# Attention kernel: value sums of a unit's last step placed in the next unit, and at most two runs of sums per step

## The diff under test

The value sums of a unit's last step no longer stand at its end: they are made in slots 1 and 3 of the next unit's first step. The waits between scores, exponentials and sums now run across units (a unit's first two scores wait for the exponentials of two slots before as well). Each step's sums come in two runs instead of up to three: a step with two pieces of sums has one in each run, as before, and a step with three pieces (7 of 20 steps in a unit) has the first two in its first run, in slot 1, and nothing in slot 2. The lists of pieces become one table that holds the same slots; pieces that share a slot are now sorted by the fraction behind the slot and then by the table's order, so that two pairs stand the other way round: in slot 71 the transpose of the row maxima (MT) comes ahead of the q/k piece, and in slot 76 a pooling maximum (PM) comes ahead of the group mean (GM).

```diff
-OUT_PARTS = 3
-OUT_FIRST = [(), (), (0,), (1, 2)]
-OUT_OTHER = [(), (0,), (1,), (2,)]
...
-FRONT_L0 = (
-    every(10.5, 1, [("XN0", r) for r in range(K)]) + [(11, ("PN", 0))]
-    + every(18, 2, [("F", k) for k in range(CHUNKS)]) + [(21, ("A", 0)), (21, ("A", 1)), (22, ("DYN", 0))]
-    + every(40, 3, [("Y", 0), ("Y", 1)])
-    + every(46, 1.7, [("O", n) for n in range(8)])
-    + every(49, 2, [("ST", 1, k) for k in range(CHUNKS)])
-    + [(60, ("GM", 1)), (64, ("GV", 1))] + every(65.5, 1, [("XN1", b) for b in range(BANDS)])
-)
...
-    middle = every(first + SPLIT_LAG, gap, [("QM", g, k) for k in range(CHUNKS)]) if g == 1 else []
-    return every(first, gap, [("QK", g, k) for k in range(CHUNKS)]) + middle
...
-MAX_FIRST, MAX_LAST = 10, 67
-norm = lambda b: every((4 * BAND_END[b] + 4) % N_EXP, 0.7, [("NP" if BAND_END[b] == N_STEPS else "N", b, n) for n in range(N_PARTS)])
...
+PLAN = {
+    0: {"NP": [4, 4.7, 5.4, 6.1, 6.8, 7.5], "P2": [11, 14], "XN0": [10.5, 11.5, 12.5], "PN": [11], "F": [18, 20, 22, 24, 26, 28],
+        "A": [21, 21], "DYN": [22], "COPY": [20], "N0": [28, 28.7, 29.4, 30.1, 30.8, 31.5], "Y": [40, 43],
+        "O": [46, 47.7, 49.4, 51.1, 52.8, 54.5, 56.2, 57.9], "ST1": [49, 51, 53, 55, 57, 59],
+        "N1": [60, 60.7, 61.4, 62.1, 62.8, 63.5], "GM1": [60], "GV1": [64], "XN1": [65.5, 66.5, 67.5],
+        "QK0": [66.5, 68.9, 71.3, 73.7, 76.1, 78.5], "PLACE": [67], "MT": [71]},
+    1: {"NP": [4, 4.7, 5.4, 6.1, 6.8, 7.5], "V": [0, 2, 4, 6, 8], "N0": [28, 28.7, 29.4, 30.1, 30.8, 31.5],
+        "QK1": [36, 42.1, 48.2, 54.3, 60.4, 66.5], "QM": [40, 46.1, 52.2, 58.3, 64.4, 70.5], "P0": [38, 40],
+        "N1": [60, 60.7, 61.4, 62.1, 62.8, 63.5], "ST0": [64.5, 65, 65.5, 66, 66.5, 67], "PLACE": [67], "P1": [69, 71],
+        "PM": [70, 73, 76], "MT": [71], "GM0": [76], "GV0": [78]},
+}
+MAX_AT = {g: [(N_MAX * (n - 9) // 57 - N_MAX * (n - 10) // 57 if 10 <= n < 67 else 0) for n in range(N_EXP)] for g in (0, 1)}
+OUT_AT = {g: [(2, 3) if n in (0, *BAND_END) else (1, 3) for n in range(N_STEPS)] for g in (0, 1)}
...
+def pieces_of(g, kinds):
+
+    made = []
+    for kind in PLAN[g]:
+        if kind not in kinds:
+            continue
+        for n, slot in enumerate(PLAN[g][kind]):
...
+            made.append((int(slot), slot, piece))
+    made.sort(key=lambda p: p[1])
+    return [(slot, piece) for slot, _, piece in made]
...
-FULL_0 = COPY + FRONT_L0 + qk_front(0, 66.5, 2.4) + norm(0) + norm(1) + [(MT_SLOT, ("MT", 1))]
-FULL_1 = norm(2) + v_front(0, 0, 2) + qk_front(1, 36, 6.1) + norm(0) + P_01[:2] + norm(1) + P_01[2:] + [(MT_SLOT, ("MT", 0))]
...
 PHASES = {
-    ("open", 0): by_slot(STATS_EARLY + FULL_0),
-    ("body", 1): by_slot(FULL_1 + STATS_0 + PM_0),
-    ("body", 0): by_slot(norm(2) + P_2 + FULL_0),
-    ("close", 1): by_slot(FULL_1),
-    ("close", 0): by_slot(LAST_0),
-    ("last", 1): by_slot(LAST_1),
+    ("open", 0): by_slot(stats_first() + pieces_of(0, L0_PIECES + LIVE + ("COPY",))),
+    ("body", 1): pieces_of(1, tuple(PLAN[1])),
+    ("body", 0): pieces_of(0, tuple(PLAN[0])),
+    ("close", 1): pieces_of(1, V_FIRST + LIVE + ("NP", "P0", "P1")),
+    ("close", 0): pieces_of(0, LIVE + ("NP", "P2", "COPY")),
+    ("last", 1): pieces_of(1, ("NP", "N0", "N1", "P0", "P1")) + [(END, ("N", BANDS - 1, n)) for n in range(N_PARTS)] + [(END, ("P", BANDS - 1, n)) for n in range(2)],
 }
...
+def max_steps_at(g, slot):
+
+    done = sum(MAX_AT[g][:slot])
+    return range(done, done + MAX_AT[g][slot])
...
                 n = HG * s + j
                 if n == 0:
                     pe.wait_ge(s_mrow, 16 * 2 * (u + 1))
-                if n >= 2:
+                if N_EXP * u + n >= 2:
                     pe.wait_ge(s_ex, N_EXP * u + n - 1)
...
-            def output_step(u, s, g, odd, thirds=range(OUT_PARTS)):
-
-                if not thirds:
-                    return
+            def output_step(u, s, g, odd, run, runs):
+
                 kind, b, blocks, side = STEPS[s]
                 first_of_band = s == 0 or STEPS[s - 1][1] != b
                 last_of_band = s + 1 == N_STEPS or STEPS[s + 1][1] != b
-                if 0 in thirds:
+                if run == 0:
                     pe.wait_ge(s_ex, N_EXP * u + HG * (s + 1))
                     if first_of_band:
                         pe.wait_ge(s_left, START + BANDS * u + b)
-                if 0 in thirds and g == 0 and s == len(PAIR_STEPS):
+                if run == 0 and g == 0 and s == len(PAIR_STEPS):
...
                 for n, (bank, c0, cnt, at, kc) in enumerate(todo):
-                    if n * (OUT_PARTS - 1) // (len(todo) - 1) not in thirds:
+                    if n * runs // len(todo) != run:
                         continue
...
-                if OUT_PARTS - 1 in thirds:
+                if run == runs - 1:
                     last.then_inc(s_pv, 1)
...
             def phase(part, it, a, g, odd):
                         slot = HG * s + j
                         score_step(u, s, j, g)
                         if part != "last":
-                            for n in max_steps_at(slot):
+                            for n in max_steps_at(g, slot):
                                 max_step(u + 1, n, 1 - g)
                         for p in pieces_at(part, g, slot):
                             piece(p, part, it, a, g)
                         if s > 0:
-                            output_step(u, s - 1, g, odd, OUT_FIRST[j] if s - 1 in (0, *BAND_END) else OUT_OTHER[j])
-                output_step(u, N_STEPS - 1, g, odd)
+                            runs = OUT_AT[g][s - 1]
+                            for n in range(len(runs)):
+                                if runs[n] == j:
+                                    output_step(u, s - 1, g, odd, n, len(runs))
+                        elif part != "open":
+                            runs = OUT_AT[1 - g][N_STEPS - 1]
+                            for n in range(len(runs)):
+                                if runs[n] == j:
+                                    output_step(u - 1, N_STEPS - 1, 1 - g, odd if g == 1 else 1 - odd, n, len(runs))
+                if part == "last":
+                    output_step(u, N_STEPS - 1, g, odd, 0, 1)
                 for p in pieces_at(part, g, END):
                     piece(p, part, it, a, g)
...
-                if j == 0:
-                    act.wait_ge(s_pv, START + N_STEPS * u + max(s - 1, 0))
+                if j == 0 and N_STEPS * u + s >= 2:
+                    act.wait_ge(s_pv, START + N_STEPS * u + s - 1)
                 act.wait_ge(s_sc, START + N_EXP * u + n + 1)
                 nc.scalar.activation(probs[s % 2][:, j, 0:w], score[n % 2][:, 0:w], ACT.Exp).then_inc(s_ex, 1)
...
-                        n = misc("first" if part == "open" else part, it, ("QK", 1, CHUNKS - 1))
+                        before = [("QK", 1, CHUNKS - 1), ("V", 0, V_STEPS - 1)]
+                        if part == "open":
+                            n = max(misc("first", it, p) for p in before)
+                        else:
+                            n = max(misc(part, it, p) for p in before)
                         dve.wait_ge(s_full, n)
```

More of the change, by code:

```diff
@@ L173, in v_front @@
[L173 to L180, removed]
-    middle = every(first + SPLIT_LAG, gap, [("QM", g, k) for k in range(CHUNKS)]) if g == 1 else []
-    return every(first, gap, [("QK", g, k) for k in range(CHUNKS)]) + middle
-N_PARTS = 6
-MT_SLOT = 71
-MAX_FIRST, MAX_LAST = 10, 67
-norm = lambda b: every((4 * BAND_END[b] + 4) % N_EXP, 0.7, [("NP" if BAND_END[b] == N_STEPS else "N", b, n) for n in range(N_PARTS)])
@@ L192 @@
-P_01 = [(38, ("P", 0, 0)), (40, ("P", 0, 1)), (69, ("P", 1, 0)), (71, ("P", 1, 1))]
-P_2 = [(11, ("P", 2, 0)), (14, ("P", 2, 1))]
-COPY = [(20, ("COPY", 0))]
-FRONT_EARLY = (("ST", 0), ("GM", 0), ("GV", 0))
-by_slot = lambda pieces: sorted(pieces, key=lambda p: p[0])
-FULL_0 = COPY + FRONT_L0 + qk_front(0, 66.5, 2.4) + norm(0) + norm(1) + [(MT_SLOT, ("MT", 1))]
-FULL_1 = norm(2) + v_front(0, 0, 2) + qk_front(1, 36, 6.1) + norm(0) + P_01[:2] + norm(1) + P_01[2:] + [(MT_SLOT, ("MT", 0))]
-LAST_0 = P_2 + COPY + norm(2) + norm(0) + norm(1) + [(MT_SLOT, ("MT", 1))]
@@ L200 @@
-LAST_1 = norm(2) + norm(0) + norm(1) + P_01 + [(END, ("N", 2, n)) for n in range(N_PARTS)] + [(END, p) for _, p in P_2]
-PHASES = {
-    ("open", 0): by_slot(STATS_EARLY + FULL_0),
-    ("body", 1): by_slot(FULL_1 + STATS_0 + PM_0),
-    ("body", 0): by_slot(norm(2) + P_2 + FULL_0),
-    ("close", 1): by_slot(FULL_1),
-    ("close", 0): by_slot(LAST_0),
-    ("last", 1): by_slot(LAST_1),
-}
-FIRST = ([p for _, p in by_slot(STATS_EARLY + FRONT_L0)] + [("READY", 0)] + [("QK", 0, k) for k in range(CHUNKS)]
-         + [("V", 0, k) for k in range(V_STEPS)] + [("MT", 0)] + [p for _, p in by_slot(qk_front(1, 0, SPLIT_LAG))])
+N_PARTS = 6
@@ new lines @@
+PLAN = {
[9 rows of a table added]
+}
+MAX_AT = {g: [(N_MAX * (n - 9) // 57 - N_MAX * (n - 10) // 57 if 10 <= n < 67 else 0) for n in range(N_EXP)] for g in (0, 1)}
```

(49 more changed lines are left out.)

## What the kernel has to compute

```python
x = x + L0_conv(_gn(x), ...)      # dynamic 3x3 convolution between two 1x1 convolutions
x = x + L1_conv(_gn(x), ...)      # window attention, below
...
WIN = 8; HEADS = 8; d = C // heads          # 16 channels a head, 6x6 windows of 64 tokens
qkv = xf @ w_qkv.T + b_qkv
q, k, v = _chunk(...)                       # (B, heads, nh, nw, 64, 16)
k9 = concatenate 3x3 neighbouring windows of k   # 576 keys a window
v9 = concatenate 3x3 neighbouring windows of v
attn = einsum('bhxyqd,bhxykd->bhxyqk', q * scale, k9)
attn = where(valid neighbour, attn, -1e9)
attn = softmax(attn, axis=-1)
out = einsum('bhxyqk,bhxykd->bhxyqd', attn, v9)
out = out @ w_proj.T + b_proj
```

## Baseline

| | |
|---|---|
| time, median of 3 | 5548.02 us (5544.24 to 5550.66) |
| profiled execution: its time, its span | 5562.85 us, 5561.1 us |
| TensorE (PE) busy | 5055.2 us, 91% |
| VectorE (DVE) busy | 3877.7 us, 70% |
| ScalarE (ACT) busy | 3297.1 us, 59% |
| chain that ended last, shares | PE 68%, DVE 13%, sync queue (SPq) 8%, ACT 4%, DMA 3%, issue 2%, POOL 1% |
| granted TensorE clock | 0.969 |

### Profiler output for the unedited kernel

One profiled execution on the slowest core, in us unless ns is written; L12 is line 12 of the kernel. 1 busy time (PEld: TensorE's weight loads), 2 busy tenths in 40 slices (PEclk: granted clock), 3 DMA queues, 4 the chain that ended last, 5 costly groups with the idle time before them and its releaser, 6 DMA issues.

```text
span 5561.1 us, 124599 instructions
## 1 busy us (share of the span) xinstructions
PE 5055.2 (91%) x50182; PEld 2268.4 (41%) x50182; DVE 3877.7 (70%) x8391; ACT 3297.1 (59%) x6689; POOL 1154.4 (21%) x1484
## 2 busy tenths in 40 slices
PE   6899899999999999999999999989999999999898
PEld 2344444444444444444444444444444444444443
DVE  4576776676776767767767667777677777676774
ACT  1566665666655566655656565666566665666665
POOL 1221121221222212212112122222121122221120
PEclk9999999999999999999999999999999999999999
DMA  2234324234232343332432423433324423334322
GB/s 57 42 61 76 69 52 72 42 70 76 53 68 47 61 76 64 57 58 51 76 70 53 73 43 66 76 60 60 58 51 76 76 53 67 51 58 76 69 43 41
DMA packets 185392, 340.39 MB, mean 61 GB/s; under 512 B 69376, under 2 KB 119168, under 8 KB 180720
## 3 DMA queue, kind: packets, MB, share of 16 engines
q1 hardware_dynamic: 184816, 332.42, 33.1%
HBM read 38.85 MB, written 37.75 MB: 14 GB/s over the span
## 4 chain that ended last, share of the span: by engine, by line
PE 68%; DVE 13%; SPq 8%; ACT 4%; DMA 3%; issue 2%; POOL 1%; DVEq 0%; POOLq 0%; ACTq 0%
PE score L630 17%; PE misc L630 16%; PE mxp L630 16%; PE acc_a L630 12%; DVE max_pair L1049 7%; PE acc_b L630 6%; SPq L454 4%; SPq L455 4%; DMA k_rows<-split_h 3%; ACT split_h L859 2%; DVE rest L1014 1%; DVE turned L1068 1%; ACT probs L893 1%; DVE att L1078 1%; ACT rest L864 1%
## 5 line engine op out<-in xcount | busy, mean ns | idle before, releaser
L893 ACT ACTIVATE probs<-score 128x512 f32<-128x512 f32 (+2 forms) x5120 | 2609.6, 532 | 1491.7 <-PE score L630 1461.1
L1049 DVE TENSOR_REDUCE max_pair<-mxp 128x1 f32<-128x384 f32 (+1 forms) x3840 | 2022.8, 574 | 820.9 <-PE mxp L630 810.8
L630 PE MATMUL score<-q_rows,k_rows 104*128 104x256 bf16 (+3 forms) x9216 | 1831.7, 276 | 63.0 <-ACT probs L893 51.8
L630 PE MATMUL mxp<-k_rows,q_rows 96*128 96x384 bf16 (+3 forms) x10752 | 1612.1, 281 | 195.7 <-DMA k_rows<-split_h 115.6
L630 PEld LDWEIGHTS score<-q_rows,k_rows 104*128 104x128 bf16 x9216 | 688.6, 99 | 1360.8 <-ACT probs L893 660.2
L630 PE MATMUL acc_a<-probs,v_tok 128*17 128x256 f32 (+4 forms) x15360 | 1077.3, 351 | 8.8
L630 PEld LDWEIGHTS mxp<-k_rows,q_rows 96*128 96x128 bf16 (+1 forms) x10752 | 671.5, 106 | 616.8 <-DVE max_pair L1049 224.9
L577 POOL TENSOR_TENSOR split_l<-rest,split_m 128x384 bf16<-128x384 f32 x384 | 350.9, 914 | 833.8 <-DVE split_m L1017 434.7
L630 PE MATMUL acc_b<-probs,v_tok 128*17 128x256 f32 (+2 forms) x8704 | 503.7, 303 | 0.0
L1049 DVE TENSOR_REDUCE max_side<-mxp 128x2 f32<-128x384 f32 (+1 forms) x768 | 369.5, 506 | 188.8 <-PE mxp L630 188.7
L630 PEld LDWEIGHTS acc_a<-probs,v_tok 128*17 128x17 f32 x15360 | 263.1, 96 | 500.2 <-issue 354.5
(11 more groups left out here) (78 smaller groups left out, 3145.2 us busy)
## 6 DMA issues: line engine op xcount, KB each, us to landing
q_rows<-split_h SPq DMA_DIRECT2D x768, 72.0 KB, 2.5
k_rows<-split_h SPq DMA_DIRECT2D x768, 72.0 KB, 2.6
x_in<-in_x SPq DMA_DIRECT2D x32, 1152.0 KB, 6.7
k_rows<-split_m SPq DMA_DIRECT2D x512, 72.0 KB, 2.6
q_rows<-split_m SPq DMA_DIRECT2D x512, 72.0 KB, 2.5
out<-x_old SPq DMA_DIRECT2D x96, 384.0 KB, 2.8
v_tok<-v_tok SPq DMA_DIRECT2D x256, 102.0 KB, 5.1
k_rows<-split_l SPq DMA_DIRECT2D x256, 72.0 KB, 2.6
```

The lines of the kernel that those rows point to most:

```text
L630: return nc.tensor.matmul(o, lhsT, rhs, start=start, stop=stop, skip_group_check=True)
L893: nc.scalar.activation(probs[s % 2][:, j, 0:w], score[n % 2][:, 0:w], ACT.Exp).then_inc(s_ex, 1)
L1049: nc.vector.tensor_reduce(dst, src, AX.X, ALU.max, negate=True).then_inc(s_mr, 1)
```

## Timing with the edit

The kernel needs nearly the same time, 0.31% less.

| | before | after |
|---|---|---|
| time, median of 20 runs | 5544.30 us | 5526.67 us (5511.48 to 5554.15) |
| ratio, 95% interval | | 0.9969 (0.9955 to 0.9983) |
| span of the profiled execution, granted clock | 5561.1 us, 0.969 | 5546.0 us, 0.965 |

The change makes the kernel 0.3% faster, as forecast (5523 us, range 5485 to 5556). The two profiled executions are among the longer ones of their kernels (5562.85 us before, 5547.82 us after), so what is summed from traces need not equal the difference of the medians.

A forecast was written before the change was run, and what follows sets the result against it. TensorE, 91% busy, was taken to bound the kernel except at seams between units. About 0 from the move and 25 us, about half of 49 us, from fewer runs of sums gave 5523 us, range 5485 to 5556.

The forecast's parts named there:

- 25 us saved by merging: Seven steps of each unit lose a run of sums: 49 us saved on TensorE, about half reaching the end.
- 0 for the move: At the seam, last sums fill waits for exponentials, at most 51.8 us, returned as waiting for k rows: about 0.
- 0.11 us a run: Sums of 192 columns take 0.45 us start to start before a score, 0.34 us before further sums.
- the discount to half: Of the 49 us saved by fewer runs of sums, about half, 25 us, was expected to reach the end.
- VectorE's 13% of the chain: The chain hangs on VectorE for 13% of the span, one reason that only about half of 49 us arrives.
- runs near the seam whose saving would go into the wait for the rows: A run saved near the seam only lengthens the wait for k rows; no separate size given.
- scores that would wait longer: Slots without sums leave scores waiting for exponentials more often; at 0.5 us per unit over the saving, about 5580 us.
- the loading at one seam: k rows start loading with the old unit's last score, at 2716.31, and land at about 2726.4; the move leaves this unchanged.

## Review

### Why the prediction was right in its time and wrong in two of its terms

**The main cause.** The gain is that of the merged runs of value sums (two runs a step in place of up to three), less a loss from the move of the last step's sums into the next unit. Merging alone took the kernel to 5504.82 us (ratio 0.9918, 0.9900 to 0.9936); the move alone took it to 5577.90 us (1.0053, 1.0034 to 1.0072); together they gave 5526.67 us (0.9969).

**Direction and time.** Forecast was 5523 us, faster; measured 5526.67 us. The two terms of the sum were 25 us saved by merging and 0 for the move. They were about 45 us saved (0.82% of 5550 us) and 29 us lost (0.53%). That their errors of 20 us and 29 us nearly cancelled is luck, and it is why the time fits.

**What a merged run saves.** The forecast took 0.11 us a run from two places of the trace, 49 us in all. As a mean that was about right: with merging alone, the middle of second-half units got 0.92 us shorter for 7 runs, 0.13 us each, though all of it was saved in slots 39 to 50 and 67 to 79. The step that failed is the discount to half. It was argued from VectorE's 13% of the chain, from runs near the seam whose saving would go into the wait for the rows, and from scores that would wait longer. Little of that happened: TensorE's waits for row maxima rose only from 68.2 to 73.0 us, the wait for the rows fell from 115.6 to 91.4 us, and scores waited 49.9 us for exponentials, 51.8 before; only sums waited 15.8 us for them, which is new. A share of the chain tells where the chain runs, not that a shorter TensorE would stand waiting there.

**What the move gives and what takes it back.** The forecast said that time saved on exponentials returns as a wait for the k rows, since the landing (when the rows are in place, and the first row maximum of the next unit can start) stays where it is. That is shown: in the changed kernel exponentials cost 24.3 us less and the wait for the rows 25.0 us more, and from the exponential of slot 79 to the first row maximum of first-half units it takes 10.31 us (10.29 before). Into second-half units it takes 12.47 us (12.31 before), so there the landing comes 0.16 us later. The forecast read the loading at one seam into a first-half unit, where it starts with the last score of the old unit (0.09 us behind it, at 29 of 29 seams). At seams into second-half units it starts with GpSimd's last part of q and k (0.14 us behind it, and 2.34 us behind the last score, at 29 of 29).

**What the forecast lacked.** It set an idle of the same length as equal wherever it lies. Before, TensorE's idle at the seam (from a unit's slot 79 to the first row maximum in the next unit's slot 10) was scattered between scores; the move gathers it into one longer gap ahead of the first row maximum. At seams into second-half units the move alone left this idle as it was, 2.09 us before and 2.14 us with it, but the last gap grew from 1.28 to 1.70 us; into first-half units it was 3.81 and 3.80 us, and the gap grew from 2.39 to 3.04 us. In slots 0 to 20 of 60 units, 211.6 us are at half clock (1.2 GHz) with the whole change and 160.5 us with merging alone (204.8 us with the move alone, 119.5 us before). From the landing to slot 12 the changed kernel takes 0.49 us longer than merging alone in first-half units and 0.32 us in second-half units. The Trainium skill tells of the same course ("TensorE: Matmul & The Clock Gate", "HAM oscillation — how this bites in real kernels"): matmuls that wait for a DMA between bursts begin each burst at the lower clock. This trace agrees at most seams into first-half units, 27 of 29 with the change and 28 of 29 before it, and at 14 of 29 into second-half units, none before: behind one such gap a group of sums took 1.41 us, before the change as after it, that takes 0.77 us later in the unit.

**That the clock does it was tried by adding work.** Matmuls without use, about 1 or 2 us of them ahead of each first row maximum, brought half clock in slots 0 to 20 from 211.6 to 10.2 us and the changed kernel from 0.9969 to 0.9934 (0.9917 to 0.9951), some 19 us faster. This alone doesn't show what the move costs, as half clock that stood there before the change is gone too. Second-half units show it. Without the added matmuls the move made such a unit 0.69 us longer on the kernel before (0.70 us beside merging), at 31 seams some 21 us of the 29 us lost, all between slot 79 of the unit before and slot 16. With them no half clock is left in these units, and the move costs 0.19 us, all of it ahead of the landing. So by estimate, from these two figures, about 0.5 of the 0.7 us is the clock behind the gap. The changed order of pieces is cleared here as well: from slot 16 to slot 79 the changed kernel takes 58.73 us and merging alone 58.75 us.

**What stays open.** In first-half units the loss isn't resolved. The move changed their length by -0.31 us on the kernel before, by +0.60 us beside merging and by -1.18 us with the added matmuls, and what their half clock does in slots 60 to 79 outweighs the rest: it went from 102.4 to 256.0 us between merging alone and the same kernel with the added matmuls, in slots that the added matmuls do not touch, and why isn't settled. That kernel took 5533.73 us, slower than merging alone; its first-half units grew by 1.62 us in slots 60 to 79 and by 0.36 us ahead of the first row maximum, where the added matmuls overfilled the gap. Nor does the clock of whole executions tell the kernels apart: the median granted clock was 0.971 with merging alone and 0.971 with the whole change. So the value of the move at an undisturbed clock is known for second-half units only; as it stands it loses 0.5%. With the first row maximum four slots later it lost 35 us as well, but there at another wait, for GpSimd's dynamic kernel, which was 94.0 us without the move and 125.5 us with it.

### What to carry to other kernels

Before counting a filled wait as a gain, look for the next event whose time is fixed, here the landing of rows that are issued one by one: what is saved ahead of it becomes idle ahead of it. Idle time that is gathered can cost more than the same time scattered, when the engine's clock falls behind it (here in second-half units), so read the granted clock behind a wait as well as the wait, and at more than one seam. And time a change's parts alone: here a part worth 0.8% came together with one that cost 0.5%.

### What the hardware showed that was not expected

More work made the changed kernel faster: with added matmuls ahead of the first row maximum, 48 matmuls and a granted clock of 1.00 in the 6 us behind three successive seams into first-half units, where 24 to 26 at 0.50 stood without them. With merging alone the same added work made the kernel slower (5533.73 us in place of 5504.82). Second-half units, whose first row maximum waits less (1.27 us on average before the change, 1.66 us after), had no half clock in slots 0 to 20 before and 61.4 us after.
